# Perceiver kernel: TensorE turns the identity, unread, at three places where it would wait

## The chip, the cores and the metric

The kernel runs on one core of one Trainium2 chip. The metric is the device time of one execution in microseconds (us); lower is better. TensorE does matmuls and transposes, ScalarE (ACT in the rows) activations, VectorE (DVE) elementwise work and reductions, GpSimd (POOL) some more of these, and SyncE (SP) starts transfers.

## The reference

Two perceiver layers over 256 latent rows of width 512 and 4096 context rows of width 256. Each layer is cross-attention, self-attention and a feed-forward. Two pieces matter here:

```python
# layer 0, cross-attention: 16 heads, head width 128
q = rmsnorm(q, gq); k = rmsnorm(k, gk)
attn = softmax(einsum('bqhd,bkhd->bhqk', q, k) * scale)
out = einsum('bhqk,bkhd->bqhd', attn, v).reshape(B, Sq, H * D) @ Wo
...
# layer 1, self-attention (16 heads of 32, only the 64 largest scores of a row kept), then feed-forward
xn = layer_norm(x); xq = round(xn * 127 / max|xn|) / (127 / max|xn|); wq = sign-like rounding of w
y = xq @ wq.T + b     # twice: 512 -> 2048, gelu, 2048 -> 512, each with its own norm and rounding
```

## The kernel before, in words

Each stage is a block in which every engine runs its own hand-written list of instructions; semaphores (`wait_ge`, `then_inc`) order them against one another, and there is no scheduler. Instructions of one engine run in the order of the code.

**Layer 0's cross-attention** (`cross0_attention`) works through heads, and for each head through 8 chunks of 512 context rows. TensorE's body for head `h` makes, chunk by chunk: transposes of the probabilities of head `h-1` (`transposes`, L425), scores of head `h` (`scores`, L415 to L417), keys of the following chunk (`keys`, L394 to L396, into `cross_k_ps`), weighted sums of head `h-1` (`values`, L437 and L439), and last the sums of squares of the following chunk (`sums`, L404 and L405). `sums` waits for squares that ScalarE (L499, L501) and VectorE (L574) make of the keys just computed. Head 0 has no head before it: in `body(0, True, False, False)` there are no transposes and no values, and so nothing stands between `keys` and `sums`. The PSUM tile `t_ps` (`cross_t_ps`) is not used in head 0. The bodies of the later heads, a hardware loop over heads 2 to 14 among them, have all parts.

**Layer 1's self-attention** (`self_attention_1`) runs 12 steps of two tiles each. In a step VectorE searches the top scores, ScalarE scales the probabilities (L2402), TensorE turns them (`turn`, L2239, into `self1a_t_ps`), ScalarE copies them out, and TensorE multiplies by the values (`output`, L2254, matmuls with 32 output columns each). In all steps but the last TensorE makes the scores of the next step ahead of that. After the last step come half of the output projection of tile 0 (`rows_of_tile0(1)`, L2297) and its bias (L2308, a matmul over one row), which end TensorE's part of the block; the next block starts when all engines are through.

**The last feed-forward** (`feed_forward_1`) handles two tiles of 128 rows. TensorE does the first product of both (L2574), and then waits while ScalarE does the gelu and VectorE norms and rounds the hidden rows (L2606 to L2657, tile 0 first, then tile 1). ScalarE makes the rounded bf16 copy (L2553), TensorE turns it (L2585), ScalarE copies that out (L2557), and TensorE does the second product (L2590, tile 0 and then tile 1), which VectorE adds to the rows (L2676) before they go out.

Of the kernel before, what the change touches and what calls it, by code (L numbers as in the profile page):

```python
# [21 lines left out]
P = 128  # L22
S = 256
QT = S // P
# [16 lines left out]
def at_least(eng, sem, value):  # L41

    if not isinstance(value, int) or value > 0:
        eng.wait_ge(sem, value)
# [15 lines left out]
class Tiles:  # L60
# [14 lines left out]
    def sem(self, name):  # L75
        handle = self.ctx.enter_context(self.nc.semaphore(f"{self.stage}_{name}"))
        self.used.append(handle.num)
        return handle


def clear_semaphores(nc, finished):
# [225 lines left out]
def cross0_attention(nc, T, c, qT, ctxT_hi, ctxT_lo, ctx_hl, buffers, wk_raw, wk_loaded):  # L307
# [10 lines left out]
    with ExitStack() as ctx:  # L318
# [18 lines left out]
        s_ps, t_ps, pc_ps = (t.psum("s_ps", [P, QT, CH]), t.psum("t_ps", [P, QT, CH]),  # L337
                             t.psum("pc_ps", [P, QT, 2 * CD]))
# [13 lines left out]
        def following(h, ch):  # L352

            if ch + 1 < NCH:
                return h, ch + 1
            return None if isinstance(h, int) and h == H - 1 else (h + 1, 0)
# [26 lines left out]
        def _(pe):  # L383
            def keys(h, ch):
                if ch == 0:
                    pe.wait_ge(wk_split, 2 * h + 2)
                n = 8 * h + ch
                at_least(pe, khi_done, n)
                at_least(pe, klo_done, n)
                at_least(pe, sq_done, n)  # L390
                cols = slice(ch * CH, (ch + 1) * CH)
                for k in range(CC):
                    w = slice(k * D, (k + 1) * D)
                    nc.tensor.matmul(k_ps[:], wk_hi[:, w], ctxT_hi[:, k, cols], start=(k == 0), stop=False)  # L394
                    nc.tensor.matmul(k_ps[:], wk_hi[:, w], ctxT_lo[:, k, cols], start=False, stop=False)
                    last = nc.tensor.matmul(k_ps[:], wk_lo[:, w], ctxT_hi[:, k, cols],  # L396
                                            start=False, stop=(k == CC - 1))
                last.then_inc(k_done, 1)
# [21 lines left out]
            def transposes(g, ch, tiles=range(QT)):  # L420
                for q in tiles:
                    pe.wait_ge(exp_done, 16 * g + 2 * ch + q + 1)
                    for j in range(TPC):
                        at = ch * CH + j * P
                        last = nc.tensor.transpose(t_ps[:, q, j * P:(j + 1) * P], probs[:, q, at:at + P],  # L425
                                                   c["ident"][:])
                    last.then_inc(t_done, 1)
# [31 lines left out]
            def body(h, has_scores, has_values, has_output):  # L459
                g, o = h - 1, h - 2  # L460
                alone = has_values and not has_scores
                if alone:
                    transposes(g, 0)
                for ch in range(NCH):
                    ahead = following(h, ch) if has_scores else None
                    if has_values and has_scores:
                        transposes(g, ch)
                    if has_scores:
                        scores(h, ch)
                    if ahead:  # L470
                        keys(*ahead)
                    if has_output and ch in (TURN_AT, OUTPUT_AT):

                        pe.wait_ge(log_done, 8 * h + ch + 1 if has_scores else 8 * H)
                        (turn_pc if ch == TURN_AT else output)(o)
                    if alone:
                        for q in range(QT):
                            values(g, ch, [q])
                            if ch + 1 < NCH:
                                transposes(g, ch + 1, [q])  # L480
                    elif has_values:
                        values(g, ch)
                    if ahead:
                        if has_output and ch == TURN_AT:
                            pe.wait_ge(pcT_done, o + 1)
                        if has_output and ch == OUTPUT_AT:
                            pe.wait_ge(stored, o + 1)
                        sums(*ahead)
# [1636 lines left out]
def self_attention_1(nc, T, c, fw, weights, rows_ready, wv, wv_loaded, out):  # L2125
# [11 lines left out]
    NS = 2 * len(SLOTS)  # L2137
# [7 lines left out]
    with ExitStack() as ctx:  # L2145
# [5 lines left out]
        with ExitStack() as ctx2:  # L2151
# [9 lines left out]
            e_ps, s_ps, t_ps, o_ps = (t.psum(n, [P, 2, CH]) for n in ("e_ps", "s_ps", "t_ps", "o_ps"))  # L2161
            chain = [t.sem(f"chain{a}") for a in range(2)]
            mask_steps, masks_made, opposite_made, proj_done, proj_read, s_done, searched, shifts_made, exp_done, \
                rinv_done, normed, t_done, t_copied, o_done, stored = map(t.sem, (
                    "mask_steps", "masks_made", "opposite_made", "proj_done", "proj_read", "s_done", "searched",
                    "shifts_made", "exp_done", "rinv_done", "normed", "t_done", "t_copied", "o_done", "stored"))
# [49 lines left out]
            def _(pe):  # L2216
# [17 lines left out]
                def turn(s):  # L2234
                    for i, a, g in tiles(s):
                        pe.wait_ge(normed, i + 1)
                        at_least(pe, t_copied, i - 1)
                        for b, at, _, count, place in turned(s):
                            last = nc.tensor.transpose(t_ps[0:count, a, place:place + P],  # L2239
                                                       probs[:, a, at:at + count], c["ident"][:])  # L2240
                        last.then_inc(t_done, 1)
# [52 lines left out]
                def rows_of_tile0(half):  # L2294
                    pe.wait_ge(stored, half + 1)
                    for k in (2 * half, 2 * half + 1):
                        nc.tensor.matmul(o_ps[:, 0, :], attnT[:, k, 0:P], w["wo"][:, k, :], start=(k == 0), stop=False)  # L2297

                for s in range(NS):
                    if s + 1 < NS:  # L2300
                        score(s + 1)
                    if s == len(SLOTS) + 1:
                        pe.wait_ge(loaded["wo"], 16)
                        rows_of_tile0(0)
                    turn(s)
                    output(s)
                rows_of_tile0(1)
# [179 lines left out]
def feed_forward_1(nc, c, fw, out, rows_ps, attnT, wo, bo):  # L2487
# [4 lines left out]
    with ExitStack() as ctx:  # L2492
# [11 lines left out]
        chain, moments_done, log_done, rstd_done = map(t.sem, ("chain", "moments_done", "log_done", "rstd_done"))  # L2504
        rows_done, in_ready, in_turned, in_copied, y1_done, h_ready, gelu_done = map(
            t.sem, ("rows_done", "in_ready", "in_turned", "in_copied", "y1_done", "h_ready", "gelu_done"))
        back_made, rounded, h_quantised, h_turned, h_copied, y2_done, x_done, stored = map(
            t.sem, ("back_made", "rounded", "h_quantised", "h_turned", "h_copied", "y2_done", "x_done", "stored"))
        turned = t.psum("turned", [P, 2, 8, P], BF16)
        y_ps = t.psum("y_ps", [P, 4, CH])  # L2510
# [49 lines left out]
        @block.tensor  # L2560
        def _(pe):
            for k in range(HC):
                nc.tensor.matmul(rows_ps[:, 1, :], attnT[:, k, P:S], wo[:, k, :], start=(k == 0), stop=False)
            nc.tensor.matmul(rows_ps[:, 1, :], c["ones"][0:1, :], bo, start=False, stop=True).then_inc(rows_done, 1)
            for q in range(QT):
                pe.wait_ge(in_ready, q + 1)
                for k in range(HC):
                    last = nc.tensor.transpose(turned[:, q, k, :], inq[:, q, k * P:(k + 1) * P], fw.identb[:])
                last.then_inc(in_turned, 1)
                pe.wait_ge(in_copied, q + 1)  # L2570
                for n in range(4):
                    at_least(pe, h_ready, 4 * (q - 1) + n + 1)
                    for k in range(HC):
                        last = nc.tensor.matmul(y_ps[:, n, :], aT1[:, k, q * P:(q + 1) * P],  # L2574
                                                w1q[:, k, n * CH:(n + 1) * CH], start=(k == 0), stop=(k == HC - 1))
                    last.then_inc(y1_done, 1)
            pe.wait_ge(h_ready, 8)
            for q in range(QT):
                for half in range(2):
                    n = 2 * q + half  # L2580
                    pe.wait_ge(h_quantised, n + 1)
                    at_least(pe, h_copied, n - 1)
                    for k in range(8):
                        at = (8 * half + k) * P
                        last = nc.tensor.transpose(turned[:, half, k, :], hq[:, at:at + P], fw.identb[:])  # L2585
                    last.then_inc(h_turned, 1)
                for half in range(2):
                    pe.wait_ge(h_copied, 2 * q + half + 1)
                    for k in range(8 * half, 8 * half + 8):
                        last = nc.tensor.matmul(y_ps[:, q, :], aT2[:, k, q * P:(q + 1) * P], w2q[:, k, :],  # L2590
                                                start=(k == 0), stop=(k == NI - 1))
                last.then_inc(y2_done, 1)
# [178 lines left out]
```

## Time and profile before

| | us |
|---|---|
| median of 3 runs | 1870.26 (1867.0 to 1872.38) |
| the profiled execution | 1868.03 |
| its span | 1866.3 |
| TensorE busy | 1710.1 (92% of the span) |
| ScalarE busy | 1123.7 (60%) |
| VectorE busy | 1091.6 (58%) |
| TensorE's mean granted clock | 0.941 of full speed |

The span is what the profile shows from the first to the last instruction; the execution's time is 1.7 us longer. The granted clock of TensorE has two levels, full (1.00, 2.4 GHz) and half (0.50, 1.2 GHz); a value between them is a stretch that has some of both. In the table TensorE is busy nearly always, but that is an average: in three places it waits, and the stage is then limited by a chain through other engines.

### The profile page before, as it was taken

The numbers are of one execution on the slowest core, as the hardware profiler recorded it, in microseconds if no ns is written. First come the engines' busy times: TensorE is split into PE (matmuls) and PEld (weight loads), VectorE is DVE, ScalarE is ACT, GpSimd is POOL, SyncE is SP. The second block draws the span as 40 slices with busy tenths as digits, with TensorE's granted clock in tenths as the row PEclk, the third lists the DMA queues.
The fourth block names the chain that finished last, engine by engine and source line by source line (L and its number), as shares of the span: only waits on it lengthen the run. The fifth ranks groups of instructions, "written<-read, shape, count | busy, mean of one in ns | idle before, by whom it ended". The sixth has DMA issues, their size and how long they took to land. (4 is left out here: it accounts for less than half of the span.)

```text
span 1866.3 us, 32302 instructions
## 1 busy us (share of the span) xinstructions
PE 1710.1 (92%) x10530; PEld 1324.7 (71%) x10530; DVE 1091.6 (58%) x2632; ACT 1123.7 (60%) x2327; POOL 286.1 (15%) x207
## 2 busy tenths in 40 slices
PE   7689999999999999999999999978999999985665
PEld 6378888888888888888885765557777777543332
DVE  3555655656556565555641341457777767528977
ACT  5467777777777777777761321125666666526824
POOL 2000000000000000000000000024555554610920
PEclk9789999999999999999999999989999999986558
DMA  7000000000000000000015233032323222540000
GB/s 269 19 6 4 7 6 3 6 6 3 6 3 5 6 6 3 6 3 6 4 53 188 91 114 147 12 77 66 75 66 74 65 69 66 192 148 29 2 1 12
DMA packets 53778, 89.41 MB, mean 48 GB/s; under 512 B 9505, under 2 KB 19241, under 8 KB 52530
## 3 DMA queue, kind: packets, MB, share of 16 engines
q1 hardware_dynamic: 53106, 87.65, 15.2%
q8 instruction: 55, 0.90, 0.2%
q10 hardware_dynamic: 576, 0.52, 0.1%
q14 instruction: 41, 0.34, 0.1%
HBM read 60.88 MB, written 0.52 MB: 33 GB/s over the span
## 5 line engine op out<-in xcount | busy, mean ns | idle before, releaser
L437 PE MATMUL cross_pc_ps<-layer_ctx_hl,cross_pt_hi 128*128 128x512 f32 x1024 | 371.3, 402 | 1.9 <-DVE cross_pt_lo L589 1.8
L589 DVE TENSOR_TENSOR cross_pt_lo<-cross_t_ps,cross_pt_hi 128x512 fp32r<-128x512 f32 x256 | 165.6, 686 | 333.3 <-ACT cross_pt_hi L532 333.3
L439 PE MATMUL cross_pc_ps<-layer_ctx_hl,cross_pt_lo 128*128 128x256 f32 x1024 | 286.9, 280 | 0.0
L437 PEld LDWEIGHTS cross_pc_ps<-layer_ctx_hl,cross_pt_hi 128*128 128x128 f32 x1024 | 192.4, 188 | 47.8 <-ACT cross_pt_hi L532 2.5
L1925 DVE TENSOR_REDUCE cross_chunk_max<-cross_ps 128x1 f32<-128x512 f32 (+1 forms) x256 | 172.0, 685 | 86.4 <-PE cross_ps L1525 84.5
L439 PEld LDWEIGHTS cross_pc_ps<-layer_ctx_hl,cross_pt_lo 128*128 128x128 f32 x1024 | 193.3, 189 | 3.7
L1676 ACT ACTIVATE cross_probs<-cross_ps 128x512 f32<-128x512 f32 x256 | 145.5, 596 | 82.9 <-PE cross_ps L1555 75.7
L520 ACT ACTIVATE cross_probs<-cross_probs,cross_negmax 128x512 f32<-128x512 f32 x256 | 183.6, 731 | 2.3 <-DVE cross_negmax L611 2.3
L499 ACT ACTIVATE cross_sq_hi<-cross_k_ps 128x512 fp32r<-128x512 f32 x128 | 76.6, 599 | 169.7 <-PE cross_k_ps L396 169.7
L600 DVE CUSTOM_DVE_ANT_0 cross_probs<-cross_s_ps,cross_rrms 128x512 f32<-128x512 f32 x256 | 166.0, 684 | 17.3 <-PE cross_s_ps L417 9.2
L1381 POOL TENSOR_TENSOR cross_halves<-cross_probs 128x512 f32<-128x512 f32 x120 | 152.9, 1303 | 12.6 <-ACT cross_probs L1676 12.6
L808 POOL MEMSET self0a_mask<- 128x384 f32 x1 | 0.4, 418 | 954.4 <-POOLq L83 954.4
L532 ACT ACTIVATE cross_pt_hi<-cross_t_ps 128x512 fp32r<-128x512 f32 x256 | 137.8, 587 | 10.9 <-PE cross_t_ps L425 10.7
L425 PE MATMUL cross_t_ps<-keep_ident,cross_probs 128*128 128x128 f32 x1024 | 134.8, 273 | 0.0
L425 PEld LDWEIGHTS cross_t_ps<-keep_ident,cross_probs 128*128 128x128 f32 x1024 | 120.1, 141 | 17.9 <-ACT cross_probs L520 1.7
L509 ACT ACTIVATE cross_rrms<-cross_ms_ps,keep_eps 128x512 f32<-128x512 f32 x128 | 88.5, 691 | 65.5 <-PE cross_ms_ps L405 65.5
L415 PE MATMUL cross_s_ps<-cross_k_hi,cross_q_hi 128*128 128x512 f32 x256 | 113.7, 444 | 0.0
L574 DVE TENSOR_TENSOR cross_sq_lo<-cross_squares,cross_sq_hi 128x512 fp32r<-128x512 f32 x128 | 88.4, 691 | 37.0 <-ACT cross_squares L501 36.3
L1525 PE MATMUL cross_ps<-cross_stacks,cross_queries 96*128 96x512 f32 (+1 forms) x256 | 105.3, 431 | 2.5 <-DVE cross_chunk_max L1925 0.9
L394 PE MATMUL cross_k_ps<-context_ctxT_hi,cross_wk_hi 128*128 128x512 f32 x256 | 101.2, 395 | 4.6 <-DVE cross_wk_lo L561 4.6
L1555 PE MATMUL cross_ps<-cross_queries,cross_stacks 98*128 98x256 f32 x512 | 102.0, 291 | 2.4 <-ACT cross_probs L1676 2.4
L416 PE MATMUL cross_s_ps<-cross_k_lo,cross_q_hi 128*128 128x512 f32 x256 | 103.7, 405 | 0.0
(399 smaller groups left out, 3604.6 us busy)
## 6 DMA issues: line engine op xcount, KB each, us to landing
cross_stacks<-cross_k_hi SPq DMA_DIRECT2D x256, 64.0 KB, 2.0
cross_stacks<-cross_k_lo SPq DMA_DIRECT2D x128, 64.0 KB, 2.0
queries_wq<-in_wq SPq DMA_DIRECT2D x4, 1024.0 KB, 8.9
queries_raw<-in_ctxT SPq DMA_DIRECT2D x4, 1024.0 KB, 8.2
queries_raw<-in_ctx SPq DMA_DIRECT2D x4, 1024.0 KB, 5.8
layer_rows_w<-in_wo SPq DMA_DIRECT2D x4, 1024.0 KB, 8.3
layer_wide_w<-in_wq_s SPq DMA_DIRECT2D x4, 1024.0 KB, 13.2
layer_rows_w<-in_wo_s SPq DMA_DIRECT2D x1, 4096.0 KB
```

What stands on the lines that cost most here:

```text
L415: nc.tensor.matmul(s_ps[:, q, :], q_hi[:, rows], k_hi[:], start=True, stop=False)
L425: last = nc.tensor.transpose(t_ps[:, q, j * P:(j + 1) * P], probs[:, q, at:at + P], c["ident"][:])
L437: nc.tensor.matmul(pc_ps[:, q, :], pt_hi[:, q, cols], ctx_hl[:, tile, :], start=(tile == 0), stop=False)
L439: last = nc.tensor.matmul(pc_ps[:, q, 0:CD], pt_lo[:, q, cols], ctx_hl[:, tile, 0:CD], start=False, stop=(tile == NT - 1))
L520: nc.scalar.activation(probs[:, q, cols], probs[:, q, cols], ACT.Exp, bias=negmax[:, q:q + 1], accum_out=chunk_sum[:, q, ch:ch + 1]).then_ ...
L532: nc.scalar.activation(pt_hi[:, q, :], t_ps[:, q, :], ACT.Copy).then_inc(pthi_done, 1)
L589: nc.vector.tensor_tensor(pt_lo[:, q, :], t_ps[:, q, :], pt_hi[:, q, :].bitcast(F32), ALU.subtract).then_inc(ptlo_done, 1)
L600: nc.vector.tensor_tensor_reduce(out=probs[:, q, ch * CH:(ch + 1) * CH], in0=s_ps[:, q, :], in1=rrms[:], scale=1.0, scalar=LOWEST, op0=ALU ...
L1381: nc.gpsimd.tensor_tensor(halves[:, (4 * m + 2 * half + pair) % SUMS, :], probs[:, first % SLOTS, :], probs[:, (first + 2) % SLOTS, :], AL ...
L1525: nc.tensor.matmul(ps[:, ring_bank("max", p, k), 0:width(p)], queries[0:STACK, HG * (p // NCH) + j, q * P:(q + 1) * P], stacks[0:STACK, p ...
L1676: nc.scalar.activation(probs[:, n % SLOTS, :], ps[:, SCORE + n % 2, :], ACT.Exp, scale=SCALE1).then_inc(exp_done, 1)
L1925: nc.vector.tensor_reduce(chunk_max[:, k, p % SPAN:p % SPAN + 1], ps[:, ring_bank("max", p, k), 0:width(p)], AX_X, ALU.max)\
```

## The change

A function `keep_running` issues `count` transposes of the 128 x 128 f32 identity into a PSUM place whose content nobody reads before it is overwritten. It is called in three places: in head 0 of layer 0's cross-attention 14 times per chunk, between `keys` and `sums` (8 chunks, 112 transposes); in the last of self-attention's 12 steps, 32 transposes ahead of `turn`; and 58 in the last feed-forward between the first and the second product, in three parts: 20 once the first product has been read, 30 once all six moments of VectorE's row norms are there, and 8 once the first half of tile 0's hidden rows is rounded. Nothing is removed and nothing else is moved.

```diff
+def keep_running(nc, c, place, count):
+
+    for _ in range(count):
+        nc.tensor.transpose(place, c["ident"][:], c["ident"][:])
@@ cross0_attention, TensorE's body
                     if ahead:
                         keys(*ahead)
+                        if not has_values:
+                            keep_running(nc, c, t_ps[:, 0, 0:P], 14)
@@ self_attention_1, TensorE's steps
+                    if s == NS - 1:
+                        pe.wait_ge(t_copied, 2 * s)
+                        keep_running(nc, c, t_ps[:, 0, 0:P], 32)
                     turn(s)
                     output(s)
@@ feed_forward_1, TensorE
             pe.wait_ge(h_ready, 8)
+            keep_running(nc, c, y_ps[:, 0, 0:P], 20)
+            pe.wait_ge(moments_done, 3 * QT)
+            keep_running(nc, c, y_ps[:, 0, 0:P], 30)
+            pe.wait_ge(rounded, 1)
+            keep_running(nc, c, y_ps[:, 0, 0:P], 8)
             for q in range(QT):
```

The new function stands ahead of the rest of the code, so line numbers grow by 6 and more in the changed kernel. TensorE in head 0 of layer 0's cross-attention, from the last keys of one chunk to the first scores after it; first before, then now (`cross_k_ps` are the keys, `cross_ms_ps` the sums of squares, `cross_t_ps` the place that is written unread):

```order
L395 MATMUL cross_k_ps<-context_ctxT_lo,cross_wk_hi 128x512
L396 MATMUL cross_k_ps<-context_ctxT_hi,cross_wk_lo 128x512
L404 MATMUL cross_ms_ps<-cross_sq_hi,keep_ones 128x512
L405 MATMUL cross_ms_ps<-cross_sq_lo,keep_ones 128x512
L415 MATMUL cross_s_ps<-cross_k_hi,cross_q_hi 128x512
```

```order
L401 MATMUL cross_k_ps<-context_ctxT_lo,cross_wk_hi 128x512
L402 MATMUL cross_k_ps<-context_ctxT_hi,cross_wk_lo 128x512
L84 MATMUL cross_t_ps<-keep_ident 128x128 x14
L410 MATMUL cross_ms_ps<-cross_sq_hi,keep_ones 128x512
L411 MATMUL cross_ms_ps<-cross_sq_lo,keep_ones 128x512
L421 MATMUL cross_s_ps<-cross_k_hi,cross_q_hi 128x512
```

The 14 transposes stand ahead of the two sums, which wait for the squares. TensorE at the end of self-attention's steps and in the first rows of what follows, before and now (`self1a_t_ps` are turned probabilities, `self1a_o_ps` the attention's output and then its projection):

```order
L2254 MATMUL self1a_o_ps<-self1a_probsT,self1a_v 32x32 x16
L2239 MATMUL self1a_t_ps<-keep_ident,self1a_probs 100x128
L2239 MATMUL self1a_t_ps<-keep_ident,self1a_probs 68x128
L2239 MATMUL self1a_t_ps<-keep_ident,self1a_probs 36x128
L2239 MATMUL self1a_t_ps<-keep_ident,self1a_probs 100x128
L2239 MATMUL self1a_t_ps<-keep_ident,self1a_probs 68x128
L2239 MATMUL self1a_t_ps<-keep_ident,self1a_probs 36x128
L2254 MATMUL self1a_o_ps<-self1a_probsT,self1a_v 32x32 x24
L2297 MATMUL self1a_o_ps<-self_wo,self1b_attnT 128x512 x2
L2308 MATMUL self1a_o_ps<-self_rows,keep_ones 128x512
```

```order
L2262 MATMUL self1a_o_ps<-self1a_probsT,self1a_v 32x32 x16
L84 MATMUL self1a_t_ps<-keep_ident 128x128 x32
L2247 MATMUL self1a_t_ps<-keep_ident,self1a_probs 100x128
L2247 MATMUL self1a_t_ps<-keep_ident,self1a_probs 68x128
L2247 MATMUL self1a_t_ps<-keep_ident,self1a_probs 36x128
L2247 MATMUL self1a_t_ps<-keep_ident,self1a_probs 100x128
L2247 MATMUL self1a_t_ps<-keep_ident,self1a_probs 68x128
L2247 MATMUL self1a_t_ps<-keep_ident,self1a_probs 36x128
L2262 MATMUL self1a_o_ps<-self1a_probsT,self1a_v 32x32 x24
L2305 MATMUL self1a_o_ps<-self_wo,self1b_attnT 128x512 x2
L2319 MATMUL self1a_o_ps<-self_rows,keep_ones 128x512
```

The 32 transposes stand between the output of step 10 and the real transposes of step 11.

## Rows read from the trace of the kernel before

**Rows 1.** The page, part 2: granted clock in 40 slices, tenths of full speed

```profile
PEclk9789999999999999999999999989999999986558
```

**Rows 2.** Stretches of heads 0 and 1: length, busy us by engine, PEclk, DMA share, GB/s

```profile
60.00:72.60 12.60, 8.01 (x31) 5.51 (x32) 6.36 (x14) 6.21 (x12) 0.00 (x0) 1.00 0.00 1
72.60:76.20 3.60, 3.60 (x10) 2.79 (x10) 1.40 (x4) 1.22 (x2) 0.00 (x0) 0.53 0.00 0
...
113.80:117.10 3.30, 3.30 (x10) 2.79 (x11) 1.71 (x3) 2.02 (x4) 0.00 (x0) 0.50 0.00 0
```

**Rows 3.** Timeline of ScalarE, first reader of each chunk's keys: start, duration

```profile
69.85 0.60 ACT L499 ACTIVATE cross_sq_hi<-cross_k_ps 128x512 fp32r<-128x512 f32 x1 [1.50 <-PE cross_k_ps L396]
...
105.13 0.60 ACT L499 ACTIVATE cross_sq_hi<-cross_k_ps 128x512 fp32r<-128x512 f32 x1 [2.53 <-PE cross_k_ps L396]
...
110.66 0.60 ACT L499 ACTIVATE cross_sq_hi<-cross_k_ps 128x512 fp32r<-128x512 f32 x1 [1.53 <-PE cross_k_ps L396]
```

**Rows 4.** Timeline of TensorE: a chunk of head 0, and eight transposes of head 1

```profile
63.91 0.39 PE L396 MATMUL cross_k_ps<-context_ctxT_hi,cross_wk_lo 128*128 128x512 f32 x1
66.25 0.47 PE L404 MATMUL cross_ms_ps<-cross_sq_hi,keep_ones 128*128 128x512 f32 x1 [1.95 <-issue]
...
121.79 1.04 PE L425 MATMUL cross_t_ps<-keep_ident,cross_probs 128*128 128x128 f32 x8
122.58 0.47 PE L415 MATMUL cross_s_ps<-cross_k_hi,cross_q_hi 128*128 128x512 f32 x1
```

**Rows 5.** Busy time by stretch, layer 1's cross-attention

```profile
1253.40:1255.80 2.40, 0.00 (x0) 0.00 (x0) 1.78 (x4) 1.17 (x4) 0.00 (x0) 1.00 0.26 62
...
1257.20:1260.50 3.30, 3.30 (x12) 2.81 (x11) 0.88 (x2) 0.76 (x2) 1.26 (x1) 0.50 0.27 67
...
1264.40:1268.20 3.80, 2.15 (x19) 1.47 (x17) 3.61 (x10) 1.91 (x5) 0.00 (x0) 1.00 0.18 44
1268.20:1276.00 7.80, 6.92 (x46) 6.00 (x47) 5.04 (x9) 5.91 (x12) 2.70 (x3) 1.00 0.15 36
```

**Rows 6.** Timeline of TensorE inside the stretch from 1264.4 us

```profile
1264.46 1.05 PE L1414 MATMUL cross_ps<-keep_ident,cross_probs 128*128 128x128 f32 x8
1266.77 1.03 PE L1534 MATMUL cross_ps<-keep_ident,cross_shift_parts 128*2 128x128 f32 x8 [1.25 <-DVE cross_shift_parts L1947]
```

**Rows 7.** Timeline of TensorE, self-attention's last step

```profile
1801.39 1.12 PE L2254 MATMUL self1a_o_ps<-self1a_probsT,self1a_v 128*32 128x32 f32 x32
1807.55 1.60 PE L2239 MATMUL self1a_t_ps<-keep_ident,self1a_probs 128*100 128x128 f32 x6 [5.04 <-ACT self1a_probs L2402]
...
1811.26 3.78 PE L2297 MATMUL self1a_o_ps<-self_wo,self1b_attnT 128*128 128x512 f32 x4 [0.72 <-ACT self1b_attnT L2409]
1814.97 2.07 PE L2308 MATMUL self1a_o_ps<-self_rows,keep_ones 1*128 1x512 f32 x2
```

**Rows 8.** Timeline of VectorE, first instruction of the last feed-forward

```profile
1817.34 0.69 DVE L2630 TENSOR_TENSOR keep_x<-keep_x,self1a_o_ps 128x512 f32<-128x512 f32 x1 [10.59 <-PEq L2151]
```

**Rows 9.** Busy time by stretch, self-attention's last step

```profile
1811.20:1817.10 5.90, 5.78 (x6) 1.67 (x6) 0.00 (x0) 0.00 (x1) 0.00 (x0) 0.50 0.00 0
```

**Rows 10.** Timeline of TensorE, the same kind of projection at full clock

```profile
1203.08 3.70 PE L1431 MATMUL cross_ps<-cross_entry_w,cross_probs 128*128 128x512 f32 x8 [0.69 <-ACT cross_probs L1759]
1206.71 1.12 PE L1435 MATMUL cross_ps<-cross_probs,keep_ones 1*128 1x512 f32 x2
```

**Rows 11.** Timeline of TensorE, last feed-forward, tile 0's first turning and second product

```profile
1850.34 1.01 PE L2585 MATMUL ffn_turned<-ffn1w_identb,ffn_hq 128*128 128x128 bf16 x8 [11.37 <-ACT ffn_hq L2553]
...
1852.49 4.61 PE L2590 MATMUL ffn_y_ps<-ffn1w_w2q,ffn_aT 128*128 128x512 bf16 x16
```

**Rows 12.** Chain that ended last, in order of time: start, duration

```profile
1857.32 1.15 ACT ffn_hq L2553
...
1859.43 3.64 PE ffn_y_ps L2590 x16
```

**Rows 13.** Busy time by stretch, the end of the last feed-forward

```profile
1854.70:1863.10 8.40, 7.27 (x44) 3.27 (x41) 4.40 (x7) 4.12 (x4) 0.00 (x0) 1.00 0.08 31
```

## Prediction

> **What bounds the kernel now.** The page's row of the clock comes first: 9 tenths or more in most slices, but 7 and 8 in the second and third, and 8, 6, 5, 5, 8 in the last five [rows 1]. All three places lie in these. Then come the busy times by stretch, and at each place the timeline, to see who waits for TensorE there.
>
> Place one, head 0 of layer 0. From 60 to 72.6 us TensorE is busy 8.01 of 12.6 us at full clock; then the clock is half (0.53) for 3.6 us in which TensorE is busy all the time, and so on in turns; the first real matmuls of head 1 (113.8 to 117.1 us) are at half as well, again busy throughout [rows 2]. The cause can be seen in one chunk: the last keys matmul starts at 63.91, the matmul that waits for the squares at 66.25, 1.95 us idle ahead of it [rows 4]. The reader should see that a wait of 2 us is paid twice: as itself (other engines set it, and nothing here shortens it) and as a half clock for the work behind it. That work is on the path: ScalarE's first reader of the next keys waits for TensorE each time, 1.5 us where the clock was full and 2.5 us and more where it was not [rows 3]. One chunk that is all at full clock takes 110.66 - 105.13 = 5.53 us. The five from 69.85 to 105.13 take 35.28 us, 7.06 each [rows 3].
>
> Place two, self-attention's last step. TensorE is through with step 10 at 1801.39 + 1.12 = 1802.51 and turns step 11 at 1807.55, when ScalarE has scaled it; then come the outputs, and from 1811.26 to 1817.04 the projection and its bias [rows 7], all at half clock [rows 9]. VectorE has been idle for 10.59 us when the next block starts at 1817.34 [rows 8]: it stands behind TensorE here, so this projection is on the path.
>
> Place three, the last feed-forward. The chain that ended last goes through ScalarE's rounding of tile 1 (1857.32) into the second product of tile 1 (1859.43, 3.64 us) [rows 12], and from 1854.7 to 1863.1 the clock is already full [rows 13]. Only tile 0's product (1852.49, 4.61 us, done at 1857.10) starts at half clock [rows 11], and it ends before tile 1's last rounding starts; nothing on the chain waits for it.
>
> **Does a transpose hold the clock?** The change rests on this. Layer 1's cross-attention has both cases. From 1253.4 to 1255.8 TensorE is idle, 2.4 us, and by 1257.2 the clock is half. From 1264.4 to 1268.2, 3.8 us, it is busy only 2.15 us, and the clock is full and stays so to 1276 [rows 5]; in that stretch, after the first 0.06 us, it did 8 and 8 f32 transposes against the identity and nothing else, with 1.25 us idle between them [rows 6]. Were transposes nothing to the clock, this would be a longer rest than the ones at 1253.4 and 63.91, and it should have fallen. The Trainium skill, "TensorE: Matmul & The Clock Gate", Part 4 on the PE-mode transpose, says the opposite: transpose mode doesn't count as activity, and full clock doesn't engage for it. This trace disagrees with that as far as holding goes; for raising a clock that is low it has no stretch of transposes alone. By the skill's rule place one and two would gain nothing, which is rival A.
>
> **The price of a transpose.** Eight f32 transposes take 122.58 - 121.79 = 0.79 us at full clock [rows 4], 0.099 each; at half I take double, 0.198.
>
> **Place one, what it gives.** 14 x 0.099 = 1.39 us at full clock. TensorE is free from about 64.14 (0.23 us after it starts, the pace of matmuls of 512 columns at full clock [rows 12]) to 66.25, 2.1 us, so 0.7 us are left over and `sums` is not late. At half clock 14 x 0.198 = 2.77 us, 0.7 us late; that can happen in the first chunk or two, until the clock has risen. With the clock held, the five long chunks fall to 5.53 us each: 35.28 - 27.65 = 7.6 us. The 3.3 busy us at half clock at the start of head 1 [rows 2] become 1.65, since TensorE is busy throughout and I take it for the bound there. Together 9.3 us; I take off 0.3 for the start. A slow chunk costs 7.06 - 5.53 = 1.5 us, so the bounds are 12 us, if two more chunks are slow ones in other executions before the change, and 6 us, if two still are after it. Nothing later in the program starts by a time of its own, so what is won is kept.
>
> **Place two.** At full clock the same kind of projection costs 3.63 us for 8 records (1203.08 to 1206.71) and 1.12 for the bias [rows 10]; 4 records and the bias are then 1.82 + 1.12 = 2.94 us instead of 5.78 [rows 7], 2.84 less. Whether the clock is still full at 1811 is open: it has to be raised by the 32 transposes, and then pass 3.7 us with 6 transposes and 48 matmuls of 32 columns [rows 7]. I take half, 1.4 us; bounds 0 and 2.84. Against that stands what the 32 cost: 3.2 us at full clock (done by 1805.7), 6.3 at half (1808.8, so `turn` 1.3 us late); the clock is half when they start, and I take 0.4 us. What queues behind them is `turn`, and behind it the whole chain to the next block. Net 1.0 us, between -1.3 and 2.8.
>
> **Place three.** All 58 stand in 11.37 us of idle time ahead of tile 0's transposes [rows 11]; the first 50 take 5.0 us at full clock and 9.9 at half. The last 8 take 1.6 us at half, while ScalarE's rounded copy, for which TensorE waits there anyway, takes 1.15 [rows 12]: 0.4 us late at most, and tile 0 has time (its product ends 1857.10, tile 1's starts 1859.43). Gain 0, since tile 1's product is at full clock already [rows 13]. If this cover were gone it could cost something: with tile 0's product at full clock it is 4.61 - 3.64 = 1 us sooner, the rest ahead of tile 1's product grows from 2.3 to 3.3 us with only 16 short bf16 transposes in it, and the clock could fall for that product. In part at half, as tile 0's is now, it costs 1.0 us more; all at half 3.6. I take 0.3 us for the chance of it; bounds 0 and 3.6.
>
> **Sum.** 1868.03 (the profiled execution, its span and 1.7 us around it) - 9.0 - 1.0 + 0.3 = 1858.3. The median of the runs lies 2.2 us above that execution; when the clock falls against the chunks differs from one execution to the next, and the change takes most of that difference away, so I add nothing for it. Predicted 1858 us, 0.65% less than the median.
>
> **Rivals.**
> A. A transpose doesn't count, and the clock goes as before. In place one the 14 run mostly in stretches where the clock is full (after it has risen during the keys) and cost nothing; in place two all 32 are at half, 1.3 us. 1870.3 + 1.3 = 1871.6, no change. Against it: rows 5 and 6. The chance is 10%.
> B. It counts, but not enough to hold the clock in every chunk or to raise it: half of place one, nothing of place two, 1870.3 - 4.6 = 1865.7 or so. For it: the transposes of rows 6 show a few us only. 6%.
> C. Slower. All 14 write the same 128 columns of one PSUM place, where the kernel's own go to different ones. If each had to wait for the one before, a transpose would cost its whole 1.04 - 7 x 0.099 = 0.35 us [rows 4], 14 would be 4.9 us against 2.1 free, 2.8 late in each of 8 chunks, 22 us; and 32 would be 11.2 us, `turn` 6.2 late. With the clock then held, 22 - 9.0 + 6.2 - 2.8 = 16.4 us slower, about 1886.7. It decides from (2.1 + 9.0 / 8) / 14 = 0.23 us a transpose. Against it: the second product's 16 matmuls all add into one place and take 3.64 us, 0.23 apart [rows 12]. 3%.
> The forecast itself has 81%.
>
> **Numbers.** A measurement of this kernel tells a change from none at about 0.3%, 5.6 us. The forecast's own range is 1854 to 1863: place one from 6 to 12, place two from -1.3 to 2.8, place three to a loss of 1, and the 2.2 us between median and profiled execution. With B the range that should hold 8 in 10 reaches to 1866. Faster: the forecast, and B's lower half, 0.83; same: A, the rest of B, 0.14; slower: C, 0.03.
>
> **What the profile after would show.** Right: granted clock 1.00 from about 62 us on with no stretch at 0.50 to 120, L499's starts 5.5 us apart, the wait ahead of `sums` down from 1.95 to some 0.5 us; in place two the clock up before 1808 and `turn` less than 1 us later; tile 1's second product 3.6 us as before. Wrong: halves of the clock in head 0 with the transposes in between (A, B), or transposes further apart than 0.11 us at full clock (C). In place three a second product of tile 1 of over 4 us would show the lost cover.

## The result and the profile after

| | before | after |
|---|---|---|
| median of the runs, us | 1870.26 (1867.0 to 1872.38, 5 runs) | 1857.44 (1857.1 to 1859.26, 5 runs) |
| ratio | | 0.9934, 95% interval 0.992 to 0.9949 |
| the profiled execution, us | 1868.03 | 1857.1 |
| its span, us | 1866.3 | 1855.4 |
| TensorE's mean granted clock | 0.941 | 0.948 |

Two more runs of the kernel before were timed with the kernel after; its median stayed at 1870.26. By the medians the kernel is 12.8 us faster, by the two profiled executions 10.9; 1858 was predicted. The prediction's sum stood against the profiled execution and gave 1858.3; that measured 1857.1. The page's row of the clock, which answers to [rows 1]:

```profile
PEclk9899999999999999999999999979999999996568
```

Five of the 40 digits differ. The second slice is at 8 instead of 7 and the third at 9 instead of 8: that is head 0. The one before last is at 6 instead of 5: it holds place two. The 9 that was an 8, five from the end, and the 7 that was an 8, at the start of layer 1's cross-attention, are at places that the change doesn't touch.

Place one. Stretches of the kernel after, all of head 0 and the start of head 1, to be held against [rows 2] (length, busy us of PE, PEld, DVE, ACT, POOL, granted clock, DMA share, GB/s):

```profile
60.00:72.60 12.60, 11.74 (x62) 9.17 (x63) 5.68 (x13) 6.48 (x12) 0.00 (x0) 1.00 0.00 1
...
60.00:120.00 60.00, 56.63 (x311) 45.75 (x312) 30.33 (x70) 35.79 (x68) 0.00 (x0) 1.00 0.02 5
```

The clock is full for all 60 us. Other kernels, timed and traced later, bear this out: from 67 to 110 us it is 1.00 in all nine traces of kernels with transposes in place one, and between 0.76 and 0.80 in the four without. TensorE in one chunk of it, for [rows 4]:

```profile
63.46 1.69 PE L84 MATMUL cross_t_ps<-keep_ident 128*128 128x128 f32 x14
65.57 0.47 PE L410 MATMUL cross_ms_ps<-cross_sq_hi,keep_ones 128*128 128x512 f32 x1 [0.42 <-issue]
```

1.95 us of idle time became 0.42. ScalarE's first reader of the chunks' keys, after, for [rows 3]: the third, eighth and ninth, which answer to the three rows there, and one of head 1, which stood at 125.63 us before (second fence, the kernel before):

```profile
69.22 0.60 ACT L507 ACTIVATE cross_sq_hi<-cross_k_ps 128x512 fp32r<-128x512 f32 x1 [1.56 <-PE cross_k_ps L402]
...
96.94 0.60 ACT L507 ACTIVATE cross_sq_hi<-cross_k_ps 128x512 fp32r<-128x512 f32 x1 [1.55 <-PE cross_k_ps L402]
102.52 0.60 ACT L507 ACTIVATE cross_sq_hi<-cross_k_ps 128x512 fp32r<-128x512 f32 x1 [1.58 <-PE cross_k_ps L402]
...
115.89 0.60 ACT L507 ACTIVATE cross_sq_hi<-cross_k_ps 128x512 fp32r<-128x512 f32 x1 [1.29 <-PE cross_k_ps L402]
```

```profile
125.63 0.60 ACT L499 ACTIVATE cross_sq_hi<-cross_k_ps 128x512 fp32r<-128x512 f32 x1 [1.31 <-PE cross_k_ps L396]
```

The kernel after leads by 0.68 us at the very first of these reads (58.06 us, before any transpose has run, which is not the change's doing), by 0.63 at the third, by 105.13 - 96.94 = 8.19 at the eighth and by 125.63 - 115.89 = 9.74 in head 1. Five chunks take 96.94 - 69.22 = 27.72 us, 5.54 each, instead of 35.28. Place one gave 9.74 - 0.68 = 9.1 us, to the nearest tenth.

Part of that is lost again in a place that the change doesn't touch. Between layer 0's cross-attention and its self-attention (same columns), in the kernel after and then in the one before, there 10 us later:

```profile
985.00:995.00 10.00, 7.76 (x17) 3.51 (x16) 1.12 (x2) 0.00 (x0) 0.95 (x3) 0.66 0.44 138
```

```profile
995.00:1005.00 10.00, 7.76 (x22) 3.66 (x21) 1.12 (x2) 0.00 (x0) 0.96 (x3) 1.00 0.47 148
```

Since the kernel after is 9.7 us ahead, the two are the same place of the program; it is at full clock before, and at 0.66 after. The lead at L1430 (L1422 before) in layer 1, where before stood at 1207.76 us and after at 1200.49, is 7.3 us. The traces of the experiments below have this fall or not: e5 to e9 and e11 have it, e1 to e4 and e10 do not. e8 has it without any transposes in place one, and e1, e4 and e10 are without it although they have them, so it doesn't come with place one alone. At the last step of self-attention the lead is 1801.39 - 1793.22 = 8.17: 0.9 us came back in between, in stretches that the change doesn't touch either.

Place two. TensorE after, for [rows 7]:

```profile
1793.22 1.12 PE L2262 MATMUL self1a_o_ps<-self1a_probsT,self1a_v 128*32 128x32 f32 x32
1794.27 6.07 PE L84 MATMUL self1a_t_ps<-keep_ident 128*128 128x128 f32 x32
1800.18 0.82 PE L2247 MATMUL self1a_t_ps<-keep_ident,self1a_probs 128*100 128x128 f32 x6
1801.35 1.01 PE L2262 MATMUL self1a_o_ps<-self1a_probsT,self1a_v 100*32 100x32 f32 x48 [0.35 <-ACT self1a_probsT L2390]
1803.07 1.98 PE L2305 MATMUL self1a_o_ps<-self_wo,self1b_attnT 128*128 128x512 f32 x4 [0.72 <-ACT self1b_attnT L2420]
1804.99 1.12 PE L2319 MATMUL self1a_o_ps<-self_rows,keep_ones 1*128 1x512 f32 x2
```

The clock there, after, for [rows 9], in the columns of the first fence of stretches:

```profile
1794.00:1799.00 5.00, 5.00 (x38) 4.93 (x31) 4.43 (x37) 2.38 (x14) 0.00 (x0) 0.50 0.01 3
1799.00:1806.00 7.00, 5.93 (x72) 3.42 (x70) 0.00 (x0) 2.73 (x12) 0.00 (x0) 0.99 0.00 0
```

From 1794.27 on TensorE does nothing but transposes, at half clock; at 1799 the clock is full and it stays so through the turn, the 48 thin matmuls and the projection. The next block, VectorE, for [rows 8]:

```profile
1806.40 0.69 DVE L2646 TENSOR_TENSOR keep_x<-keep_x,self1a_o_ps 128x512 f32<-128x512 f32 x1 [7.83 <-PEq L2159]
```

The lead there is 1817.34 - 1806.40 = 10.94, so place two gave 10.94 - 8.17 = 2.77 us.

Place three. TensorE after, for [rows 11] and [rows 12]:

```profile
1829.79 7.34 PE L84 MATMUL ffn_y_ps<-keep_ident 128*128 128x128 f32 x50 [3.44 <-DVE ffn_h L2660]
1838.07 1.09 PE L84 MATMUL ffn_y_ps<-keep_ident 128*128 128x128 f32 x8 [0.94 <-DVE ffn_h L2673]
...
1841.56 3.63 PE L2606 MATMUL ffn_y_ps<-ffn1w_w2q,ffn_aT 128*128 128x512 bf16 x16 [0.29 <-ACT ffn_aT L2568]
...
1848.50 3.63 PE L2606 MATMUL ffn_y_ps<-ffn1w_w2q,ffn_aT 128*128 128x512 bf16 x16 [0.29 <-ACT ffn_aT L2568]
```

Tile 0's product is 1 us shorter, tile 1's as before, and its lead is 1859.43 - 1848.50 = 10.93: nothing came of place three.

### The profile page after: what moved, and what is told of

Read it like the earlier page. It is cut to its first block and busy times, and to the rows that moved or that the text cites. A ratio compares the mean times of both kernels' runs of the same rounds, so it can differ in the third digit from the quotient of the medians.

```text
span 1855.4 us, 32705 instructions
## 1 busy us (share of the span) xinstructions
PE 1722.1 (93%) x10732; PEld 1345.5 (73%) x10732; DVE 1090.7 (59%) x2632; ACT 1122.8 (61%) x2327; POOL 285.8 (15%) x207
## 5 line engine op out<-in xcount | busy, mean ns | idle before, releaser
L1933 DVE TENSOR_REDUCE cross_chunk_max<-cross_ps 128x1 f32<-128x512 f32 (+1 forms) x256 | 172.2, 685 | 87.4 <-PE cross_ps L1533 85.3
L540 ACT ACTIVATE cross_pt_hi<-cross_t_ps 128x512 fp32r<-128x512 f32 x256 | 137.4, 586 | 10.9 <-PE cross_t_ps L431 10.7
```

The source lines that it names most:

```text
L540: nc.scalar.activation(pt_hi[:, q, :], t_ps[:, q, :], ACT.Copy).then_inc(pthi_done, 1)
L1933: nc.vector.tensor_reduce(chunk_max[:, k, p % SPAN:p % SPAN + 1], ps[:, ring_bank("max", p, k), 0:width(p)], AX_X, ALU.max)\
```

## The experiments

All are timed in 5 rounds against runs of the kernel before on the same chip, in three groups: e1 to e4, e5 to e8, and e9 to e11. The kernel before had medians of 1870.0, 1869.64 and 1870.7 us in them, so the ratios are what can be compared from group to group. "The kernel after" has 14, 32 and 20 + 30 + 8 transposes. "Swap" is another order of two waits, explained with e9; e6 and e7 have it too.

| kernel | median, us | range (runs) | ratio to before, 95% interval |
|---|---|---|---|
| after | 1857.44 | 1857.1 to 1859.26 (5) | 0.9934, 0.992 to 0.9949 |
| e1: place one alone, 14 | 1861.29 | 1859.78 to 1861.83 (6) | 0.9949, 0.9937 to 0.9962 |
| e2: place two alone, 32 | 1866.89 | 1864.14 to 1868.89 (12) | 0.998, 0.9971 to 0.9988 |
| e3: place three alone | 1871.13 | 1867.63 to 1872.63 (12) | 1.0, 0.999 to 1.0009 |
| e4: place one alone, 28 | 1866.13 | 1863.34 to 1867.4 (12) | 0.9977, 0.9969 to 0.9986 |
| e5: place one alone, 5 | 1860.26 | 1857.62 to 1861.69 (6) | 0.9944, 0.9932 to 0.9956 |
| e8: place two alone, 16 | 1870.1 | 1866.17 to 1871.61 (11) | 0.9997, 0.9989 to 1.0006 |
| e6: after + a fourth place, swap | 1857.69 | 1856.36 to 1858.18 (5) | 0.9932, 0.992 to 0.9945 |
| e7: 14, 27, no third, fourth, swap | 1856.39 | 1853.48 to 1857.68 (5) | 0.9923, 0.991 to 0.9936 |
| e9: after, swap | 1854.3 | 1852.76 to 1855.27 (5) | 0.9912, 0.9899 to 0.9925 |
| e10: 5, 32, no third, fourth shorter, swap | 1855.25 | 1853.24 to 1858.93 (6) | 0.9923, 0.9911 to 0.9935 |
| e11: 5, 32, no third, swap | 1854.4 | 1853.94 to 1855.3 (5) | 0.9915, 0.9902 to 0.9928 |

**The three places apart (e1, e2, e3).** Each has one of the three calls or groups of calls of `keep_running` and not the other two.

> Only place one is kept (14 transposes per chunk of head 0). Theory H (the transposes hold the clock through the wait, and each place pays by what stands behind its own wait): every chunk of head 0 takes 5.5 us, 9 us less up to the first chunk of head 1, so 0.9951 of before, 0.993 to 0.997. Rival S (the execution of the changed kernel was lucky in where the clock fell elsewhere, and place one is worth only half): 0.9975 or more.

> Only place two is kept (32 transposes ahead of the last turn of self-attention). Theory H: the last turn comes 0.8 us late, the projection and its bias take 3.1 us instead of 5.8 where the clock is still full, so 2 to 3 us in this execution and 0.9985 to 0.9995 as a ratio, since in some executions the clock falls again before the projection. Rival S: nothing or a loss, 1.0000 to 1.0007, if transposes raise a clock that is half only by chance.

> Only place three is kept (58 transposes between the two products of the last feed-forward). Theory H: tile 0's second product is all at full clock and 1 us shorter, but the chain goes through VectorE's norms and ScalarE's rounding to tile 1's second product, which starts and ends as before: 1.0000, within 0.0005. Rival C3 (the longer rest ahead of tile 1's product lets the clock fall for it): 1 to 3.6 us slower in the executions where that happens, up to 1.0010 in the mean.

Against the same kernel before, 1870.0 us, e1 is 8.7 us faster and e2 3.1; e3's ratio is 1.0. The parts add up: 8.7 + 3.1 = 11.8, the whole 12.8, and the intervals of the ratios are 3 to 5 us wide. e2 gained a little more than was expected of it (0.998 against 0.9985 to 0.9995). In e1's trace the first chunk was slow, since the clock was half when head 0 began (ScalarE, e1):

```profile
58.88 0.60 ACT L507 ACTIVATE cross_sq_hi<-cross_k_ps 128x512 fp32r<-128x512 f32 x1 [6.28 <-PE cross_k_ps L402]
66.98 0.60 ACT L507 ACTIVATE cross_sq_hi<-cross_k_ps 128x512 fp32r<-128x512 f32 x1 [3.56 <-PE cross_k_ps L402]
```

8.10 us instead of 5.6; the following seven are 5.56 each. This is the start for which the prediction took off 0.3 us; it costs 2.5 in some executions and nothing in others. It is not the transposes' doing: e3, which has none in place one, has the same slow first chunk, and e5, with 5, has one of 8.27 us. In e3 tile 0's product is short and tile 1's 3.63 us (L2601, e3):

```profile
1862.79 3.63 PE L2601 MATMUL ffn_y_ps<-ffn1w_w2q,ffn_aT 128*128 128x512 bf16 x16 [0.29 <-ACT ffn_aT L2563]
```

So neither the gain nor the loss that was feared is there.

**How many transposes place one needs (e4, e5).** e4 is e1 with another number, and e5 too:

```diff
-                            keep_running(nc, c, t_ps[:, 0, 0:P], 14)
+                            keep_running(nc, c, t_ps[:, 0, 0:P], 28)
```

The line above is e4's; e5 has 5.

> Place one alone, with 28 transposes per chunk instead of 14. Theory H with the price of 0.10 to 0.11 us a transpose: 28 take 2.9 to 3.1 us against 2.1 free, so each of the 8 chunks is 0.8 to 1.0 us longer, 6.4 to 8 us slower than with 14, 0.9985 to 0.9995 of before; chunks of 6.4 us with the clock full. Rival D (repeated identical transposes into one place are cheaper or dearer than real ones): at 0.075 us they would fit and nothing would change against 14; at 0.2 us each chunk would be 3.5 us longer and the kernel 1.010 of before.

> Place one alone, with 5 transposes per chunk instead of 14 (0.5 us of work in a wait of 2.1 us). Theory F (the rest has to be short, whatever fills it): 1.5 us of rest is left, the clock mostly holds, chunks of 5.5 us and 0.995 to 0.997 of before. Rival G (the wait has to be nearly filled): the clock falls in most chunks as before, chunks of 7.0 us, 0.999 to 1.000. Either way no chunk is late through the transposes themselves.

TensorE in a chunk of e4, and ScalarE's reader of two chunks of it:

```profile
64.17 3.22 PE L84 MATMUL cross_t_ps<-keep_ident 128*128 128x128 f32 x28
67.14 0.48 PE L410 MATMUL cross_ms_ps<-cross_sq_hi,keep_ones 128*128 128x512 f32 x1
```

```profile
70.66 0.60 ACT L507 ACTIVATE cross_sq_hi<-cross_k_ps 128x512 fp32r<-128x512 f32 x1 [1.41 <-PE cross_k_ps L402]
76.96 0.60 ACT L507 ACTIVATE cross_sq_hi<-cross_k_ps 128x512 fp32r<-128x512 f32 x1 [1.41 <-PE cross_k_ps L402]
```

With 28 nothing is idle ahead of `sums`, the chunk is 6.30 us instead of 5.55, and one transpose is (67.14 - 64.17) / 28 = 0.106 us. Against e1 that is 4.8 us in the times, where 6.4 to 8 were expected, and the ratio of 0.9977 lies just outside the 0.9985 to 0.9995 expected. The traces show a part of the miss: a chunk grew by 0.75 us, not by 0.8 to 1.0. Rivals C and D are refuted: the transposes write the same place, follow each other 0.106 us apart, and cost neither 0.075 nor 0.2. In e5 the five take 0.7 us of a wait of 2.1 (TensorE, then the stretches, columns as above):

```profile
66.53 0.71 PE L84 MATMUL cross_t_ps<-keep_ident 128*128 128x128 f32 x5
68.65 0.47 PE L410 MATMUL cross_ms_ps<-cross_sq_hi,keep_ones 128*128 128x512 f32 x1 [1.40 <-issue]
```

```profile
66.00:86.00 20.00, 14.39 (x67) 10.40 (x67) 9.10 (x20) 10.26 (x18) 0.00 (x0) 0.99 0.01 2
86.00:106.00 20.00, 15.79 (x74) 11.87 (x74) 9.91 (x25) 10.47 (x18) 0.00 (x0) 1.00 0.05 13
```

The clock is held all the same, with 1.40 us idle in every chunk, and e5 and e1 can't be told apart by their ratios. e10 and e11 below have 5 as well, and their clock doesn't fall in head 0 either once the first five have run. Here the wait need not be filled, only shortened.

**How many place two needs (e8).** e2 with 16 in place of 32.

> Place two alone, with 16 transposes instead of 32. At half clock they take 16 x 0.185 = 3.0 us and end 2 us before the last turn can start, so turn is not late. Theory R (what pays in place two is that the run of transposes is long enough to raise the clock, late, just ahead of the projection): with 16 the clock is raised in few executions or has fallen again, and most of the 3 us are lost: 0.9990 to 1.0000. Rival Q (16 do as well, and come without the 0.8 us of delay): 0.9975 to 0.9985, better than with 32.

TensorE, and the clock, in e8:

```profile
1801.92 3.67 PE L84 MATMUL self1a_t_ps<-keep_ident 128*128 128x128 f32 x16
1807.03 0.54 PE L2245 MATMUL self1a_t_ps<-keep_ident,self1a_probs 128*100 128x128 f32 x3 [1.43 <-ACT self1a_probs L2411]
...
1810.22 3.78 PE L2303 MATMUL self1a_o_ps<-self_wo,self1b_attnT 128*128 128x512 f32 x4 [0.72 <-ACT self1b_attnT L2418]
```

```profile
1804.50:1807.50 3.00, 1.57 (x9) 0.96 (x7) 1.73 (x17) 1.35 (x6) 0.00 (x0) 0.72 0.00 0
1807.50:1811.00 3.50, 2.41 (x53) 1.50 (x53) 0.00 (x0) 1.89 (x8) 0.00 (x0) 0.80 0.00 0
1811.00:1817.00 6.00, 5.70 (x7) 1.68 (x6) 0.69 (x1) 0.00 (x0) 0.10 (x1) 0.50 0.00 0
```

The clock rose after the 16 as well (at about 1806.2 us, 0.6 us after the last of them), but at 1809.6 it fell again, just before the projection, which costs its 3.78 us as before. Nothing is late, and nothing is gained: ratio 0.9997. So what 32 transposes make `turn` late, 0.8 us in the kernel after and 0.5 in e2 (6.67 us against 6.16), is the price of a clock that lasts to the projection. Without any transposes in place two the projection ran at half clock in the traces of before, e1, e3 and e4; in e5 the clock rose by itself in the middle of it, at 1807.3 us, and gave 1.3 of the 5.78 us. So some executions have a part of this gain already. 27, in e7 below, do with less delay: `turn` starts 1800.72 - 1794.32 = 6.40 us after the outputs of the step before, where it was 6.16 before the change and is 6.96 with 32, and the projection is as short (TensorE, e7):

```profile
1794.32 1.12 PE L2265 MATMUL self1a_o_ps<-self1a_probsT,self1a_v 128*32 128x32 f32 x32
1795.38 5.51 PE L84 MATMUL self1a_t_ps<-keep_ident 128*128 128x128 f32 x27
1800.72 1.03 PE L2250 MATMUL self1a_t_ps<-keep_ident,self1a_probs 128*100 128x128 f32 x6
...
1803.67 1.98 PE L2308 MATMUL self1a_o_ps<-self_wo,self1b_attnT 128*128 128x512 f32 x4 [0.72 <-ACT self1b_attnT L2423]
```

**A fourth place, and a gain that came from elsewhere (e6, e7, e9, e10, e11).** Layer 1's cross-attention starts with waits of 4 us, and its mean clock from 1215 to 1240 us is 0.65 in the kernel after. e6 fills these waits. The fill goes into the PSUM bank that the turning of the keys writes next, one of a ring of banks. So TensorE has to wait until this bank has been read (`wait_free`) ahead of the fill, and only then for the keys (`kn_done`), which before stood the other way round:

```diff
             def turn_keys(n):
-                pe.wait_ge(kn_done, n + 1)
                 wait_free(pe, "turn", n)
+                if n < 3:
+                    keep_running(nc, c, ps[:, ring_bank("turn", n), 0:P], (8, 26, 16)[n])
+                pe.wait_ge(kn_done, n + 1)
@@ ahead of turn_own_keys
+                    keep_running(nc, c, ps[:, ring_bank("turn", 0), 0:P], 30)
```

> The changed kernel with a fourth place: in layer 1's cross-attention, 30 transposes ahead of the turning of the own keys, and 8, 26 and 16 ahead of the first three turnings of the keys, where TensorE waits 3.9, 1.6, 3.7 and 2.5 us and the clock is half for some 17 us of the stretch from 1229 to 1261 us. Theory H: with the clock held, the key and value matmuls there take half; 3 to 6 us less than the changed kernel, 0.990 to 0.992 of before. Rival V: VectorE and ScalarE bound this stretch and TensorE's faster matmuls only wait longer: the same as the changed kernel, 0.9930 to 0.9940, or slower if a turning is late.

> Place one as it is, place two with 27 transposes (5.0 us at half clock, so turn is never late), no transposes in place three, and the fourth place of the run before. Theory H: 0.8 us less in place two if the clock is still raised, nothing for place three: 0.5 to 1 us less than the run before. If place two loses the rise with 27, it is 2 us slower than that.

e6 did not gain what was hoped; its ratio is that of the kernel after. e7's median is 1.3 us below e6's, with ranges that overlap. The 26 of e6 ran mostly at half clock (0.54 from 1234.3 to 1239.3), and the start of the stage, from the second transposes of L1430 to those of L1422, took 59.5 us (55.1 after, 56.7 before). But the head loop behind it, from the turning of the keys at 1287.54 us in the kernel after to L702, took 359.6 us instead of 362.6, and one row was missing among e6's waits. That row in the kernel after, from 1290 to 1640 us (us in total, times, longest):

```profile
PE cross_ps L1522 <- DVE cross_chunk_max L1933: 4.2, 25, 0.2
```

This pointed to the order of the two waits. e9 is the kernel after with that order alone changed; e10 has all that looked good, with shorter fills (20 and 2, 14, 8); e11 is e10 without the fourth place.

```diff
             def turn_keys(n):
-                pe.wait_ge(kn_done, n + 1)
                 wait_free(pe, "turn", n)
+                pe.wait_ge(kn_done, n + 1)
```

> The changed kernel in which TensorE, ahead of each turning of the adopted keys in layer 1's cross-attention, waits first for its ring bank and then for the keys, instead of the other way round; nothing else. Theory W (the order of the two waits gave e6 its shorter head loop of cross-attention, 359.6 us against 362.6): 1854.4 us, 3 us below the changed kernel, the stretch between L1524 of the first chunk and L702 some 359.6 us, and the waits of L1522 on DVE's chunk maxima gone. Theory X (the fills of the fourth place, or where the clock happened to fall, gave it): no change, 1857.4 us, stretch 362.6 us.

> Place one with 5 transposes, place two with 32, no third place, the waits in the new order, and the fourth place (layer 1's cross-attention, ahead of its own keys and of the first turnings) with 20 and 2, 14, 8 transposes, fewer than e6's 30 and 8, 26, 16. Theory F (a short fill holds the clock as well as a long one and is never late): against the changed kernel the start stretch of cross-attention falls from 55.1 to some 52 us, and the time is 1851 to 1854 us. Its rival (the fills are late at half clock, as the 26 were in e6, and the clock falls there anyway): the stretch is 56 us or more, and the time 1855 to 1858 us.

> Place one with 5 transposes, place two with 32, no third place, the waits in the new order, no fourth place. If the third place is worth nothing and the 5 do what the 14 do, it equals e9: by theory W 1854.4 us, by theory X 1857.4 us. e10 less this kernel is what the fourth place is worth: -1 to -3 us by theory F, 0 to +3 us by its rival.

Theory W held to a tenth: 1854.3 us, the stretch 359.6 us, and the row is gone. The ratio intervals of e9 and the kernel after just overlap, but the traces are clear: the stretch is 359.0 to 359.6 us in the five kernels with the new order and 362.6 to 362.9 in the eight with the old one. One turning, in the kernel after and in e9:

```profile
1286.74 0.63 PE L1563 MATMUL cross_ps<-cross_queries,cross_stacks 98*128 98x256 f32 x4
1287.54 0.63 PE L1522 MATMUL cross_ps<-keep_ident,cross_work 128*128 128x128 f32 x4 [0.17 <-DVE cross_chunk_max L1933]
```

```profile
1287.16 0.63 PE L1563 MATMUL cross_ps<-cross_queries,cross_stacks 98*128 98x256 f32 x4
1287.87 0.66 PE L1522 MATMUL cross_ps<-keep_ident,cross_work 128*128 128x128 f32 x4
```

From the matmuls ahead to the turning it is 0.80 us, with 0.17 idle, and then 0.71 with none; 3.0 us in some 27 turnings are 0.11 each on average, 0.09 in this one. The keys are there early (in e9 VectorE's L1925 has made them by 1286.65), the bank is freed last, by VectorE's L1933. Why the wait that ends last is cheaper when it stands first isn't shown by these runs.

e11 equals e9 (1854.4 and 1854.3): place three's 58 transposes and 9 of the 14 in each chunk of place one can go. In e11 tile 0's product is back at 4.52 us and tile 1's stays at 3.63. e10 less e11 is +0.85 us, with ranges that overlap: no gain from the fourth place. The start of the stage took 55.5 us in e10 and 55.4 in e11, where 52 were hoped for. The fills moved the half clock rather than ended it. In e10 the stretch from 1220 to 1230 us is at full clock, and the next is at 0.66; in e9 the first is at 0.66 and the next at 0.82 (e10, then e9):

```profile
1220.00:1230.00 10.00, 6.56 (x54) 6.18 (x54) 5.53 (x10) 4.99 (x12) 3.91 (x3) 1.00 0.77 167
1230.00:1240.00 10.00, 6.88 (x32) 6.13 (x33) 4.77 (x10) 2.53 (x6) 1.40 (x2) 0.66 0.17 41
```

```profile
1220.00:1230.00 10.00, 5.90 (x30) 5.50 (x30) 4.67 (x9) 3.92 (x9) 2.28 (x2) 0.66 0.81 171
1230.00:1240.00 10.00, 6.12 (x37) 5.58 (x37) 6.37 (x11) 3.69 (x7) 2.65 (x3) 0.82 0.24 59
```

e9 has the lowest median of all, with e11 level.

## Why the prediction was right

- **The clock is what place one is about, and a transpose holds it.** Right, shown by e1 and e5. The Trainium skill, "TensorE: Matmul & The Clock Gate", Part 4, says that transposes don't count as activity and that full clock doesn't engage for them. The runs, with f32 transposes of the identity, disagree on both: five hold it in place one, and in place two the clock rose while 32 transposes and nothing else ran. Rival A is refuted, and so is B, since no chunk had the half clock once the first transposes had run, and place two did gain.
- **Place one, -9.0 us.** Right: 9.1 in the traces of before and after, 8.7 in e1's times. The five chunks gave 7.56 (7.6 predicted), head 1's start 9.74 - 8.19 = 1.55 (1.65). The loss at the start is not 0.3 every time but 0 or 2.5.
- **Place two, -1.0 us.** The sign was right and the size off by a factor of three: 2.77 in the trace, 3.1 in e2's times. The term that was mis-sized is "whether the clock is still full at 1811", of which half was taken. It was full: projection and bias took 1804.99 + 1.12 - 1803.07 = 3.04 us, 2.74 less than 5.78. The delay of `turn` was 0.80 us, twice the 0.4 taken, because the clock rose only after some 5 us of transposes; in e2 it rose after 4.3 and the delay was 0.5. The prediction left out that `turn` and the outputs, at full clock, take 2.89 us up to the projection, and not 3.71: 0.82 more. 2.74 + 0.82 - 0.80 = 2.76.
- **Place three, +0.3 us.** Nothing, as the prediction's own working had it; e3 shows that the chance of a loss did not come true. e9 against e11 shows the same.
- **The price of a transpose.** 0.099 predicted and 0.106 measured at full clock (e4); at half 0.198 predicted, and (1800.72 - 1795.38) / 27 = 0.198 measured in e7; the 32 of the kernel after took 0.185 each, with the last few at full clock.
- **What was won is kept.** Not quite. 2.5 us of the lead of 9.7 went, nearly all at about 990 us, where the clock fell in one execution and not in the other.
- **The sum.** 9.7 us were predicted for the profiled executions, and the traces show 0.68 + 9.06 - 2.47 + 0.90 + 2.77 = 10.94: the lead before the first transpose, place one, what was lost at 990 us, what came back, and place two. That it is so close is in part luck: three of the five terms are not in the prediction, and they happen to add up to -0.9, against the 1.8 that place two gave more than was predicted and the 0.3 of place three that did not come.
- **Nothing added for the median.** The prediction took no account of the 2.2 us between the median before and its profiled execution, since the change should take most of that difference away. The result has this shape: the runs of the kernel after spread by 2.2 us instead of 5.4, and its profiled run lies 0.3 below its median. e1's six runs spread by 2.1 us too, and e2's and e3's twelve by 4.8 and 5.0; but e4's twelve spread by 4.1 and e5's six by 4.1 as well, so that place one is the reason isn't shown.

## What to carry to other kernels

A wait of 2 us in every period of 5.5 can cost nearly as much again as a lower clock (1.5 us in a slow chunk), when the work behind it is on the path; look for stretches at half clock in which TensorE is busy all the time, and price what the clock would give back at half of their length. A few unread transposes in the wait can be enough (5 held the clock as well as 14 here), and too many are simply work (28 lost 5 of 9 us); where the clock has to be raised first, they must last up to the work that is to be fast, so count what they make late against what they shorten. Look at small waits that repeat (0.17 us, 25 times) too, since the order of two waits on one instruction gave 3 us.

## What the runs showed of the hardware

- The clock rose during transposes of f32 alone, from 0.50 before 1799 us to 0.99 behind it, and stayed there for 7 us in which TensorE was busy 5.93, with the last of the 32, six shorter transposes, 48 matmuls of 32 columns and the projection. With 16 it rose, shortly after they had ended, and was at 0.50 again in front of the projection (e8). The same step without transposes stayed at 0.50 up to the projection (before, e1, e3, e4, e5).
- f32 transposes of 128 x 128 into one PSUM place follow each other 0.106 us apart at full clock (e4) and 0.198 at half (e7).
- Where the clock falls differs between executions even with long stretches of identical work: at the same place of the program, 985 to 995 us after and 995 to 1005 before, 0.66 in one and 1.00 in the other, at the start of head 0 half in e1 and full in the kernel after. It moves a run of this kernel by 2 to 3 us.
- In this kernel the order of two waits on one TensorE instruction was not free: about 0.11 us each time, when the one that ends last stands last in the code (362.6 us against 359.6, e9).
